# Token layout by head quads, convolution strips by head, and the down adapter's A by row gathers and transposes

## What was changed

- x1, xs, the mask and all token columns go from batch outside to head quads (4 heads by 16 batch rows in 64 adjacent columns, per channel tile). The split of x1 becomes one instruction per group on each of the two engines instead of four. LoRA matmuls now address columns of a pair or of four batch rows with a stride.
- `kd` and the strips hold the lags of one head in a run, instead of 8 heads inside each lag. The store of the convolution kernel writes runs of 32 values; a strip load reads 8 runs of 576 values for each partition; a convolution matmul takes 128 adjacent columns of weights.
- A of the down adapter is gathered as 16 ranks by 1376 values for each batch row, in 2 indirect DMAs of 128 rows, turned by 22 fp32 matmuls against the identity in three rounds (before tiles 5, 6 and 7) into PSUM banks of the next tile but one, and split from there by ScalarE and VectorE.
- The last lora_down_out runs all four adapter groups for each half of the heads, with 64 columns, instead of two groups of 128 columns.

```diff
-        kd = nc.dram_tensor("kd", [NHG * 2, KZ * HG], F16, kind="Internal").ap()
+        kd = nc.dram_tensor("kd", [NHG * 2 * HG, KZ], F16, kind="Internal").ap()
...
-        x1 = sb("x1", [P, NH, KL, NB], F32)
-        xs = sb("xs", [P, 2, KL, NB, NH], F16)
+        x1 = sb("x1", [P, NHG, 2, KL, HQ, NB], F32)
+        xs = sb("xs", [P, 2, NHG, 2, KL, HQ, NB], F16)
...
-            src = bass.AP(kd.tensor, (g * 2 + e) * KZ * HG, [[HG, CHUNK], [1, STRIP * HG]])
-            eng.dma_start(strips[g][e * CHUNK:(e + 1) * CHUNK].rearrange("p n h -> p (n h)"),
-                          src).then_inc(s_strip[g], 16)
+            src = bass.AP(kd.tensor, (g * 2 + e) * HG * KZ, [[1, CHUNK], [KZ, HG], [1, STRIP]])
+            eng.dma_start(strips[g][e * CHUNK:(e + 1) * CHUNK], src).then_inc(s_strip[g], 16)
...
-            dst = bass.AP(kd.tensor, (i * 2 * KZ + P - 1) * HG, [[CC * HG, CA], [KZ * HG, 2], [1, CC * HG]])
-            eng.dma_start(dst, khl[:, i].rearrange("a e c h -> a e (c h)")).then_inc(s_kw[i], 16)
+            dst = bass.AP(kd.tensor, i * 2 * HG * KZ + P - 1, [[CC, CA], [KZ, 2 * HG], [1, CC]])
+            eng.dma_start(dst, khl[:, i].rearrange("a e h c -> a (e h) c")).then_inc(s_kw[i], 16)
...
-                for k in range(KL):
-                    last = v.scalar_tensor_tensor(group_xs(g, 1, k), x1[:, g * HG:(g + 1) * HG, k, :], S_X,
-                                                  group_xs(g, 0, k), ALU.mult, ALU.subtract)
-                last.then_inc(s_xl, 1)
+                v.scalar_tensor_tensor(group_xs(g, 1), group_x1(g), S_X, group_xs(g, 0), ALU.mult,
+                                       ALU.subtract).then_inc(s_xl, 1)
...
-                for k in range(KL):
-                    last = s.activation(group_xs(g, 0, k), x1[:, g * HG:(g + 1) * HG, k, :], ACT.Copy, scale=S_X)
-                last.then_inc(s_xh, 1)
+                s.activation(group_xs(g, 0), group_x1(g), ACT.Copy, scale=S_X).then_inc(s_xh, 1)
...
-                  v.tensor_copy(tm[r0:r0 + 32, g].rearrange("p (q h) c -> p q h c", h=2)[:, :, ph, :],
-                                  t[32 * i:32 * i + 32, :, PT * ph:PT * ph + PT]).then_inc(s_tm, 1)
+                  v.tensor_copy(pair_t(tm[r0:r0 + 32, g], ph), pair_cols(t[32 * i:32 * i + 32], ph)).then_inc(s_tm, 1)
...
-                        t = strips[g][:, CHUNK * (o + 1):CHUNK * (o + 1) + P, hh]
+                        t = strips[g][:, hh, CHUNK * (o + 1):CHUNK * (o + 1) + P]
...
-                        last = mm(ps[0:f, BANKS[m % len(BANKS)][g], j * PT:(j + 1) * PT], bp[0:96, j, g, m * P:m * P + f],
-                                  tm[0:96, g, j, :], start=False, stop=(j == NPAIR - 1), skip_group_check=(m < NEARLY))
+                        o = tokens(ps[0:f, BANKS[m % len(BANKS)][g], :])[:, :, 2 * j:2 * j + 2]
+                        last = mm(o, bp[0:96, j, g, m * P:m * P + f],
+                                  tm[0:96, g, j].rearrange("p (h b) -> p h b", b=2), start=False, stop=(j == NPAIR - 1), skip_group_check=(m < NEARLY))
...
+            def turn_ad(i):
+                pe.wait_ge(s_af, AD_BEFORE[i] - 1)
+                if i == 0:
+                    for j in range(2):
+                        pe.wait_ge(s_gad[j], 16)
+                for m in ad_round(i):
+                    for j in range(2):
+                        at = (m % 2 * 2 + j) * P
+                        last = mm(ps[0:fsize(m), ad_bank(m), at:at + P], ad_rows[:, j, m * P:m * P + fsize(m)], eye,
+                                  start=(m % 2 == 0 and j == 0), stop=(j == 1 and (m % 2 == 1 or m == FT - 1)),
+                                  skip_group_check=True)
+                last.then_inc(s_adt, 1)
+
             for m in range(NEARLY + 1, FT):
+                if m in AD_BEFORE:
+                    turn_ad(AD_BEFORE.index(m))
+                if m - 2 in AD_BEFORE:
+                    pe.wait_ge(s_adl, 2 * AD_BEFORE.index(m - 2) + 2)
                 gate_up(m)
                 lora_up(m)
...
-                if m == 4:
-
-                    act_e.wait_ge(s_gad, 16 * NB)
-                    for q in range(NGRP):
-                        raw = ad_raw[:, q * G4:(q + 1) * G4]
-                        s.activation(ad_hl[:, q, :, 0].rearrange("p m b r -> p b m r"),
-                                     raw.rearrange("p b (m r) -> p b m r", r=R), ACT.Copy,
-                                     scale=S_W).then_inc(s_adh, 1)
-                        act_e.wait_ge(s_adh, q + 1)
-                        s.activation(raw, raw, ACT.Copy, scale=S_W).then_inc(s_ads, 1)
+                if m in AD_BEFORE:
+                    i = AD_BEFORE.index(m)
+                    act_e.wait_ge(s_adt, i + 1)
+                    for part in AD_PARTS[2 * i:2 * i + 2]:
+                        s.activation(ad_part(0, part), turned_ad(part), ACT.Copy, scale=S_W).then_inc(s_adh, 1)
...
-            for b in range(NB):
-                gather(ad_raw[:, b], ad_tab, b, s_gad)
-            gathers_issued()
+            for i in range(2):
+                gather(ad_rows[:, i], ad_tab, i, s_gad[i])
             for q in range(NGRP):
-                pool.wait_ge(s_ads, q + 1)
-                g.tensor_tensor(ad_hl[:, q, :, 1].rearrange("p m b r -> p b m r"),
-                                ad_raw[:, q * G4:(q + 1) * G4].rearrange("p b (m r) -> p b m r", r=R),
-                                ad_hl[:, q, :, 0].rearrange("p m b r -> p b m r"), ALU.subtract).then_inc(s_adl, 1)
-            pool.wait_ge(s_adl, NGRP)
-            for q in range(NGRP):
-                gather(bd_raw[:, q], bd_tab, NB + 2 + q, s_gbd)
+                gather(bd_raw[:, q], bd_tab, 2 + q, s_gbd)
             gathers_issued()
```

More of the change, by code:

```diff
@@ L49 @@
 NHG = NH // HG
+HQ = HG // 2
 XCOL = KL * NB
@@ L97 @@
 N_SMALL = C_ID + P
-NIDX = NB + 2 + NGRP
+NIDX = 2 + NGRP
 N_INT = NB + 2 * NIDX
@@ L106 @@
 DOWN_BANK = (4, 0, 1, 2, 3)
+AD_BEFORE = (5, 6, 7)
+AD_PARTS = ((0, 1), (2, 3), (4, 5), (6, 7), (8, 9), (10,))
 def build(nc, small, ints, xr, xa, wall, a_tab, b_tab, ad_tab, bd_tab, out):
@@ L133, in build @@
         stage = sb("stage", [P, 2 * 2 * 2 * FF], F16)
-        mask = sb("mask", [P, XCOL], F32)
-        y_low = sb("y_low", [P, HG, XCOL], F32)
+        mask = sb("mask", [P, 2, KL, HQ, NB], F32)
         lenf = sb("lenf", [P, NB], F32)
@@ L149, in build @@
         xr_h, xr_l = xr_hl[:, 0], xr_hl[:, 1]
-        strips2 = early[:, 2 * XR:2 * XR + 2 * HG * STRIP].rearrange("p (s n h) -> p s n h", s=2, h=HG)
-        strips_late = ad_hl[:].rearrange("p q m e b r -> p (q m e b r)")[:, 0:HG * STRIP]
-        strips = [strips2[:, 0], strips2[:, 1], strips_late.rearrange("p (n h) -> p n h", h=HG), strips2[:, 0]]
+        strips2 = early[:, 2 * XR:2 * XR + 2 * HG * STRIP].rearrange("p (s h n) -> p s h n", s=2, h=HG)
+        strips_late = ad_hl[:].rearrange("p m q e b r -> p (m q e b r)")[:, 0:HG * STRIP]
+        strips = [strips2[:, 0], strips2[:, 1], strips_late.rearrange("p (h n) -> p h n", h=HG), strips2[:, 0]]
         act = early[:, 0:2 * FT * TOK].rearrange("p (m e n) -> p m e n", m=FT, e=2)
@@ L156, in build @@
         sg = early[:, o1:o1 + 4 * TOK].bitcast(F32).rearrange("p (s n) -> p s n", s=2)
-        kd_zeros = tf[0:2 * NHG].rearrange("p q n -> p (q n)").bitcast(F16)[:, 0:(P - 1) * HG]
+        kd_zeros = tf[0:2 * NH].rearrange("p q n -> p (q n)").bitcast(F16)[:, 0:P - 1]
         xr_raw = stage[0:CHUNK, 0:2 * XR].bitcast(F32)
         b_dense = stage[:, :].rearrange("p (s e f) -> p s e f", s=2, e=2)
-        ad_raw = stage[:, 0:2 * NB * FT * R].bitcast(F32).rearrange("p (b n) -> p b n", b=NB)
-        bd_raw = stage[:, 0:2 * NGRP * NL].bitcast(F32).rearrange("p (q n) -> p q n", q=NGRP)
+        ad_rows = stage[:, 0:4 * FF].bitcast(F32).rearrange("p (i n) -> p i n", i=2)
+        bd_raw = stage[:, 4 * FF:4 * FF + 2 * NGRP * NL].bitcast(F32).rearrange("p (q n) -> p q n", q=NGRP)
         b_raw = [wd[:, e, 0:4 * FF].bitcast(F32) for e in range(2)]
         bd_hl = a_hl[:].rearrange("p e k q g b r -> p (e k q g b r)").rearrange("p (e q n) -> p e q n", e=2, q=NGRP)
-        out_sb = xs[:].rearrange("p e k b h -> p (e k b h)").bitcast(F32)
+        out_sb = xs[:].rearrange("p e g j k h b -> p (e g j k h b)").bitcast(F32)
+        x1_k = x1[:].rearrange("p g j k h b -> p (g j) k (h b)")
+        xs_k = [xs[:, e].rearrange("p g j k h b -> p (g j) k (h b)") for e in range(2)]
         af = early[:, o1 + 4 * TOK:o1 + 8 * TOK].bitcast(F32).rearrange("p (s n) -> p s n", s=2) \
@@ L226, in build @@
         T_BANK, T2_BANK = 4, 5
-        HALVES = (range(NGRP // 2), range(NGRP // 2, NGRP))
+        HALVES = (slice(0, NHG // 2), slice(NHG // 2, NHG))
         T2_AFTER = max(m for m in range(FT) if T2_BANK in BANKS[m % len(BANKS)])
-        s_par, s_small, s_gad, s_gbd = [sem(n) for n in ("parameters_in", "small_in", "ad_in", "bd_in")]
-        s_ga = [sem(f"a_in{i}") for i in range(2)]
```

(92 more changed lines are left out.)

78 lines of the change are left out of this document (38 added, 40 removed).

## The computation

```python
# x: (128, 32, 512); per batch row b a length and an adapter index
def L0(u, ..., length):                     # S4D long convolution over the last axis
    K = 2 * einsum('hn,hnl->hl', Ct, exp(dtA * arange(L))).real      # (32 heads, 512 lags)
    y = causal_convolution(u, K) + u * D[:, None]
    return y * (arange(L)[None, :] < length[:, None])[:, None, :]

def L1(x, ..., lora_indices):               # SwiGLU, 512 -> 1376 -> 512, LoRA of rank 16 per row
    def lora_add(base, inp, A, B):
        t = einsum('bri,bni->bnr', A[0][lora_indices], inp)
        return base + einsum('bor,bnr->bno', B[0][lora_indices], t) * 0.5
    gate = lora_add(x @ W_gate.T, x, A_gate, B_gate)
    up   = lora_add(x @ W_up.T,   x, A_up,   B_up)
    act  = silu(gate) * up
    return lora_add(act @ W_down.T, act, A_down, B_down)

x = x + L0(x, ..., lengths)
x = x + L1(x, ..., adapters)
```

## The kernel as it stood

| what | value |
|---|---|
| time, median of 3 | 180.91 us |
| profiled execution: its time, and the span of its slowest core (core 3) | 182.94 us, 181.1 us |
| spans of cores 0 to 7 | 171.3, 177.5, 170.3, 181.1, 171.0, 171.8, 171.8, 170.5 us |
| busy share on core 3: TensorE, VectorE, ScalarE, GpSimd | 75%, 60%, 43%, 28% |
| strip loads `early<-kd`: issue to landing, 576 KB by the page's count | 8.6 us (median) |
| weight loads of the convolution, `early` 128x128 (x192) | 161 ns each |
| weight loads of the gate and up matmuls, 128x128 | 102 ns each |
| sixteen gathers of `ad_tab` on core 3, from the first to the last | 87.59 to 109.67 us |

### One profiled run, no edit

The page is one execution under the profiler, slowest core; times in us unless marked ns, Lnnn a source line. Parts: engine busy times, 40 slices in busy tenths (PEclk is TensorE's granted clock), DMA queues, the critical chain, the costliest instruction groups (busy, mean ns, idle before and its releaser), DMA issues.

```text
span 181.1 us, 3342 instructions; the slowest of 8 cores (170.3 to 181.1 us)
## 1 busy us (share of the span) xinstructions
PE 136.3 (75%) x1393; PEld 96.8 (53%) x1393; DVE 108.6 (60%) x197; ACT 77.7 (43%) x115; POOL 51.2 (28%) x52
## 2 busy tenths in 40 slices
PE   0000094594897899798994854999999999999993
PEld 0000093494897899795642312455546854554883
DVE  3798989886895979769577321428559610030611
ACT  3257371925579264327265302986367400010000
POOL 3698835410000000000588872498000000000000
PEclk9999999669699699999999995899999999999999
DMA  4999959459999999994257762213980000000140
GB/s 79 213 337 349 291 182 221 109 97 216 220 217 231 273 200 240 218 212 156 53 162 216 212 172 58 67 51 82 260 298 1 4 0 0 4 0 0 60 147 29
DMA packets 7983, 26.89 MB, mean 148 GB/s; under 512 B 1560, under 2 KB 2464, under 8 KB 7200
## 3 DMA queue, kind: packets, MB, share of 16 engines
q1 hardware_dynamic: 6160, 20.27, 45.5%
q0 software_dynamic: 1664, 6.36, 10.9%
q10 hardware_dynamic: 144, 0.05, 0.2%
HBM read 22.02 MB, written 1.13 MB: 128 GB/s over the span
## 4 chain that ended last, share of the span: by engine, by line
PE 51%; DVE 23%; DMA 9%; issue 7%; ACT 7%; SPq 1%; DVEq 0%
PE ps L911 23%; PE ps L1021 16%; DVE xs L600 6%; DMA early<-kd 5%; ACT xs L791 5%; PE ps L941 4%; PE ps L1010 3%; DMA kd<-khl 2%; DMA ints_sb<-ints 2%; DVE bp L505 2%; PE ps L926 2%; PE ps L1027 1%; PE ps L981 1%; DVE chain L407 1%; DVE bp L509 1%
## 5 line engine op out<-in xcount | busy, mean ns | idle before, releaser
L911 PE MATMUL ps<-xs,wgu 128*128 128x512 f16 (+1 forms) x192 | 45.4, 387 | 2.5 <-issue 2.3
L1154 POOL DMA_INDIRECT stage<-ad_tab,idx x16 | 18.0, 1127 | 54.7 <-DVE bp L571 50.7
L911 PEld LDWEIGHTS ps<-xs,wgu 128*128 128x128 f16 (+1 forms) x192 | 18.8, 102 | 24.1 <-issue 6.1
L1021 PE MATMUL ps<-early,wd 128*128 128x512 f16 (+3 forms) x165 | 29.6, 337 | 0.0
L860 PE MATMUL ps<-bp 128*16 128x32 f32 x64 | 3.7, 229 | 27.1 <-DVE bp L511 27.1
L1021 PEld LDWEIGHTS ps<-early,wd 128*128 128x128 f16 (+1 forms) x165 | 15.9, 98 | 11.5
L926 PE MATMUL ps<-xs,wgu 128*128 128x128 f16 x288 | 18.5, 230 | 3.3 <-DVE xs L600 3.3
L926 PEld LDWEIGHTS ps<-xs,wgu 128*128 128x128 f16 x288 | 17.8, 104 | 3.6 <-issue 3.6
L860 PEld LDWEIGHTS ps<-bp 128*16 128x16 f32 x64 | 3.1, 120 | 27.4 <-DVE bp L511 27.3
L895 PE MATMUL ps<-early 128*128 128x128 f16 (+1 forms) x192 | 13.5, 242 | 3.4 <-DMA early<-kd 3.4
L558 DVE SCALAR_TENSOR_TENSOR wgu<-wraw,wgu 128x1024 f16<-128x1024 f32 (+1 forms) x11 | 13.6, 1239 | 3.2 <-issue 2.3
(11 more groups left out here) (131 smaller groups left out, 209.7 us busy)
## 6 DMA issues: line engine op xcount, KB each, us to landing
wraw<-wall SPq DMA_DIRECT2D x15, 512.0 KB
early<-kd SPq DMA_DIRECT2D x6, 576.0 KB, 8.6
bp<-stage SPq DMA_DIRECT2D x20, 172.0 KB, 6.4
ad_hl<-kd SPq DMA_DIRECT2D x2, 576.0 KB, 12.1
stage<-xr SPq DMA_DIRECT2D x4, 256.0 KB, 7.3
x<-xa SPq DMA_DIRECT2D x4, 256.0 KB, 11.1
y<-xs SPq DMA_DIRECT2D x3, 256.0 KB, 2.0
wraw<-wall SPq DMA_DIRECT2D x1, 384.0 KB
```

Source lines behind the costliest of these rows:

```text
L911: last = mm(o, wgu[:, m % NGU, we, c:c + f], xs[:, xe, k].rearrange("p b h -> p (b h)"), start=(k == 0 and we == 0 and xe == 0), stop=False)
L1021: mm(ps[:, bank or DOWN_BANK[k], cols], wd[0:kf, we, w], act[0:kf, m, ae, cols], start=(m == 0 and we == 0 and ae == 0), stop=False)
L1154: g.indirect_dma_start(out=dst, out_offset=None, in_=tab, in_offset=bass.IndirectOffsetOnAxis(ap=idx[:, j:j + 1], axis=0), engine_sem=s_is ...
```

## Expected

Two stretches bound the slowest core: head groups (46 to 76 us) and core 3's gaps (96 to 112.5 us). Gains and costs leave a gapless core near 171 us; the slowest joins at 171 to 172. Forecast 171.5 us, range 166.5 to 179.

## Timing with the edit

Run time went up by 6.2%.

The changed kernel is slower. The ratio of its time to the time before is 1.0616, 95% interval 1.0351 to 1.0881; its median over four executions is 198.06 us, and the two executions that the ratio uses took 192.07 and 192.78 us.

What follows compares the result with a forecast made beforehand.

Steps and rivals of the forecast that it cites:

- case for a slower kernel: Gaps stay as instruction supply, convolution waits longer for strips, TensorE waits for gathers before transposes: about 184 us, chance 0.1.
- The transposes' own price: Down adapter's A: 22 transposes on TensorE at 125 ns each, adding 2.8 us.
- The strips: Convolution strip loads: runs of 1,152 bytes instead of 9,216, adding 1 us.
- the faster weight loads: Convolution on TensorE: weights load in 161 ns against 102 ns elsewhere, so 1 us is gained.
- The gain of the token layout: Head groups, 46 to 76 us: fewer x1 split instructions let TensorE bound, recovering 3 of 4.8 us idle.
- The gaps: TensorE of core 3, 96 to 112.5 us: if they hang on the sixteen gathers, about 8 to 10 us come back.
- The copies into tm: Copies into tm, now with runs of two, add 0.8 us.
- The doubled small matmuls at the end: Small matmuls at the end, doubled in number, add 0.5 us.

Runs made afterwards that it cites:

- the first four experiments: Changed kernel with: A of down as before (182.22 and 180.43 us); strips as before (1.0291); token layout alone (175.12 and 173.60 us); transposes two tiles later (1.0044).
- the last two experiments: Changed kernel with strips as before and transposes two tiles later (0.9761); the same with each strip load cut into two loads of 1,152-byte runs (0.9929).

## Looking back

### Why the prediction was wrong

The forecast was 171.5 us with 166.5 to 179; the kernel took 192.07 and 192.78 us, 1.0616 times the time before (1.0351 to 1.0881).

**The main cause: the transposes were placed where TensorE had to wait for the epilogues.** The gathered A of the down adapter is turned in three rounds of transposes, before tiles 5, 6 and 7. Round one takes the PSUM banks of tile 3, and the epilogues were far behind there: the one that it needed ended at 105.57 us, and they came one every 3.4 to 3.5 us, while the matmuls of tile 4 were done at about 101.3. TensorE waited 4.36 us, and 2.52 us more after round three, for the split of the turned A, which stood behind two pieces of weights. After both waits its granted clock was low, 0.50 in the first round and 0.75 over the tile after round three. On core 7 the loop of tiles took 64.1 us. With the rounds before tiles 7, 8 and 9 and nothing else changed it took 52.8 us, and the ratio to the kernel before fell from 1.0616 to 1.0044 (0.9960 to 1.0129), about 10 us. This is the step that failed: the prediction counted the transposes as busy time alone and looked for no wait but that for the gathers, which it put into its case for a slower kernel. The bank that a new step takes, and the epilogue that frees it, were in the diff.

**The transposes' own price was put at half of what it is.** They were put at 125 ns each, from a row of the kernel before with 4.0 us for 32 matmuls. But that line runs 16 transposes, and these fp32 ones are listed as two matmuls each, so one is 250 ns. The 22 took 5.6 us at full clock (44 matmuls in the kernel with late rounds) and 7.4 us in the changed one, not 2.8.

**The strips were put at 1 us and cost 5 to 6.** The convolution's strips, read in runs of 1,152 bytes instead of 9,216, were to cost 1 us, and the faster weight loads to give 1 us back. With the strips as before on top of the late rounds, the ratio was 0.9761 in place of 1.0044, some 5.1 us, and the intervals do not meet. With the strips as before and the rest changed it was 1.0291 in place of 1.0616, some 5.9 us, but there they overlap. Both figures are net: a group of 64 convolution matmuls took 2.76 us at full clock with the new strips and 4.04 with the old, whose weight loads stay at 161 ns. The second convolution group started at 47 to 51 us in the changed kernel, at 43 to 47 with the strips of before. The DMA share over 50 to 80 us was already 0.95 to 1.00 before the change, so there was little to hide eight times the pieces in. Old strips, cut into runs of 1,152 bytes and twice the loads, cost 3.1 us (0.9929 against 0.9761); what the starts of the new runs at any multiple of 2 bytes and the store of the convolution kernel in runs of 64 bytes cost stays open. The Trainium skill, "DMA: Bandwidth & Descriptors", "Why small descriptors are slow", explains a cost per packet, and puts it at 27% for 256 bytes; these pieces are 4.5 times as long, and the runs show that they cost time, not by which mechanism. Its section "How a descriptor splits into AXI transactions" has starts off a 256-byte multiple cost extra beats; no run here shows that apart.

**The gain of the token layout was there.** The prediction took 3 us from idle TensorE, since the split of x1 needs one instruction per group and engine. With the strips and the down adapter as before, so that this layout was nearly all that was left of the change, the tile loop started about 5 us earlier, and two executions took 175.12 and 173.60 us. The split costs 630 and 686 ns per group on the two engines, as forecast. But part of the lead is lost again on three cores, where TensorE waits 3.9 to 4.4 us before tile 9 for an epilogue that ScalarE, waiting for the sixteen gathers, delays; in the kernel before the same cores waited 1.6 to 2.0 us.

**The gaps go with the sixteen gathers, as forecast, but that they hang on them is not shown.** In the 34 us after 91 us, TensorE's stops that no semaphore explains add up to 3.7 and 7.7 us on the two worst cores before, 5.8 and 2.6 us with the sixteen gathers put back into the changed kernel, and 4.7 and 5.0 us in the one with the token layout alone. In the kernels with two gathers of A no core has more than 2.6 us. No run changes the gathers alone, and six cores of the kernel before issue the same sixteen with stops of at most 0.75 us, so something else takes part. The prediction's case for a slower kernel, about 184 us, had the longer wait for the strips right; no row shows TensorE waiting for the gathers before its transposes.

**What is left when both costs are taken away.** With the strips as before and the late rounds, the change is 2.4% faster than before (0.9761, 0.9707 to 0.9814), at 176.3 us and not at 171.5. The late transposes lengthen the loop by about 3 us (at least 52.2 us, against 49.2 before), less than their 5.6 us of matmuls, in part because the wait of up to 2.0 us before tile 9 is gone. Some gaps stay. And 1.8 us lie outside the spans of the cores, which the prediction added up: each time is 1.8 us over the slowest core's span (192.78 against 191.0 us after, 182.94 against 181.1 before). Its terms also add up to 1.1 us over 171, which is 172.1 and not 171.5.

**Small terms missed.** The copies into tm were to cost 0.8 us more and took 220 ns as before. The doubled small matmuls at the end were to cost 0.5 us, and the part behind the tile loop took 39.2 us against 39.0 to 39.2 before. The last additions on VectorE got cheaper, 584 ns in place of 854, which nobody counted.

### What to carry to other kernels

New work in a pipelined loop needs a free PSUM bank: ask which tile's epilogue frees it, and compare the time at which that epilogue ends with the time at which the matmuls get there; an engine that is only a little ahead on average can be three tiles ahead where the loop starts. Count a wait of TensorE with the low clock after it: here 6.9 us of waiting cost 11.2 us. A gain ahead of the loop is lost again if the epilogues cannot follow: 5 us of lead became a wait of up to 4.4 us. Before a layout cuts a transfer into shorter runs to please an engine, look at the DMA share of that stretch: near 1.0, even pieces of 1,152 bytes cost 3 us here, more than half of what the changed strips cost on balance.

### What the runs showed of the hardware that had not been expected

- TensorE stops without a releaser at fixed places in its program. After the change the stops on cores 2 and 7 come after the 35th matmul of the third convolution group, after the 49th of the fourth, and after 111 of the early tiles, and on core 2 once more after 57 + 48 + 21. The distances are 126 matmuls each (29 + 48 + 49, 15 + 111, and 57 + 48 + 21), which with their weight loads are 252 instructions. The Trainium skill, "Runtime: NRT & Kernel Launch", "Instruction fetch mechanics", says that instructions are fetched by DMA in blocks of 256 and that the crossing is mostly hidden. The trace comes near the distance, but the price was not hidden: stops ran up to 3.21 us, and up to 6.8 us in sum on one core before 91 us, where the kernel before had none. With the strips as before the sums were 0 to 4.1 us, with the token layout alone 0 to 3.0 us. Over 50 to 80 us the share of the DMA engines was 0.95 to 1.00 before and 1.05 to 1.06 after the change. That the busier DMA makes the stops is an inference, which no run here tests apart.
- The clock of TensorE was higher where its waits on the split of x1 had gone. Between 50 and 80 us it was granted 0.87 to 0.94 before, and 0.99 to 1.00 with the token layout alone.
- In the kernel before, the two cores that end late go with the chip. In the profiled execution they are cores 1 and 3, 177.5 and 181.1 us, while all others end by 171.8, and they are the same two in all 13 executions on the chip of the first four experiments. On the chip of the last two experiments cores 5 and 7 were mostly the late ones (179.2 and 179.9 us against at most 172.0 in one execution). With the sixteen gathers put back into the changed kernel, it was cores 0, 2 and 4 in one execution (178.3, 175.9 and 177.5 us). Why these, no run here shows.
